# Two 64-row half tiles, one of each of two layers, placed next to each other on TensorE, with a new order of work on every engine

## What was changed

Tile 9 of half 0 in layers 1 and 2 (fields 9, 19, 29 and the empty 39, each with 32 of the 64 maps) and its weights become one tile of 64 rows for each layer. For that, the empty field 39 is filled with a copy of field 29, so that other tiles, whose rows of field 39 were padding, take over the pairs of field 29 that fall away. VectorE makes the two half tiles, `E1` on partitions 0 to 63 and `E2` on partitions 64 to 127 of a new buffer `zx`, with weights `wx` on the same partitions. TensorE multiplies `E2` of chunk c and right behind it `E1` of chunk c + 1, in fp32, into different PSUM banks. The split tiles stay 28 a chunk; the full plain tiles go from 19 to 17. The operations are cut anew and every engine's order is a new one.

```diff
+TWIN, TWIN_OF = 39, 29
-F1 = Op("plain", 1, 0, 8, 2)
-F4 = Op("plain", 2, 0, 0, 2)
-D5 = Op("plain", 2, 0, 7, 3)
+F1a = Op("plain", 1, 0, 5, 1)
+E1 = Op("half", 1, 0, 9, 1)
+F2a = Op("plain", 2, 0, 3, 1)
+F2b = Op("plain", 2, 0, 4, 3)
+E2 = Op("half", 2, 0, 9, 1)
...
+        wx = sb("wx", [P, S])
+        zx = sb("zx", [P, HALF_RING, N])
...
+        HALF_ROWS = (None, low_rows, high_rows)
+        def half_of(c, op):
+            return zx[HALF_ROWS[op.layer], (c + op.layer) % HALF_RING, :]
...
+                if op.kind == "half":
+                    if c >= HALF_RING:
+                        dve.wait_ge(used, USED_NO[op, c - HALF_RING] + 1)
+                    nc.vector.tensor_tensor(half_of(c, op), xa[low_rows, c % 2, op.tile0, :],
+                                            hb[HB_NO[op.layer, c, op.half] % HB_RING][low_rows, :], ALU.mult).then_inc(half_ready, 1)
+                    return
...
             for c in STEPS:
-                product(c, D2)
-                product(c, F2)
-                product(c, P3)
-                low(c, D2)
-                product(c, D3)
-                low(c, D3)
...
+                product(c, D1b)
+                product(c, P1c)
+                low(c, D1b)
+                product(c, D1c)
+                product(c, F1b)
+                sums01(c - 1)
+                low(c, D1c)
...
+                product(c, E2)
+                product(c, F2c)
+                product(c, P2c)
+                low(c, D2a)
+                product(c, F2d)
+                product(c + 1, D1a)
+                product(c + 1, P1a)
+                product(c + 1, E1)
+                product(c + 1, F1a)
+                low(c + 1, D1a)
+                product(c + 1, P1b)
...
-                if op.kind == "plain":
+                if op.kind == "half":
+                    if c == 0:
+                        pe.wait_ge(wx_loaded, 16)
+                    pe.wait_ge(half_ready, HALF_NO[op, c] + 1)
+                    last = nc.tensor.matmul(out, wx[HALF_ROWS[layer], :], half_of(c, op), start=first, stop=final)
+                elif op.kind == "plain":
...
+                matmuls(c, P2c)
+                matmuls(c + 1, D1a)
+                matmuls(c, E2)
+                matmuls(c + 1, E1)
+                matmuls(c + 1, P1a)
+                matmuls(c + 1, F1a)
...
+    Wp[TWIN] = Wp[TWIN_OF]
...
+        if op.kind == "half":
+            first = rows[:P // 2]
+            half = Wp[TILES * (first // (P // Q)) + op.tile0, (first + P // Q * op.half) % H]
+            continue
```

More of the change, by code:

```diff
@@ L52, in __init__ @@
         self.kind, self.layer, self.half, self.tile0, self.tiles = kind, layer, half, tile0, tiles
[L55 to L61, removed]
-F1 = Op("plain", 1, 0, 8, 2)
[L63 to L66, removed]
-F4 = Op("plain", 2, 0, 0, 2)
-P4 = Op("pool", 2, 0, 2, 3)
@@ L69 @@
-D4 = Op("dve", 2, 0, 5, 2)
-D5 = Op("plain", 2, 0, 7, 3)
[L71 to L84, removed]
+F0a = Op("plain", 0, 0, 0, 1)
+D0a = Op("dve", 0, 0, 1, 2)
+F0b = Op("plain", 0, 0, 3, 1)
+F0c = Op("plain", 0, 0, 4, 3)
+D1a = Op("dve", 1, 0, 0, 2)
+P1a = Op("pool", 1, 0, 2, 3)
@@ new lines @@
+F1a = Op("plain", 1, 0, 5, 1)
+P1b = Op("pool", 1, 0, 6, 3)
+D1b = Op("dve", 1, 1, 0, 2)
+P1c = Op("pool", 1, 1, 2, 3)
+D1c = Op("dve", 1, 1, 5, 2)
+F1b = Op("plain", 1, 1, 7, 3)
+E1 = Op("half", 1, 0, 9, 1)
+P2a = Op("pool", 2, 0, 0, 3)
+F2a = Op("plain", 2, 0, 3, 1)
+F2b = Op("plain", 2, 0, 4, 3)
+P2b = Op("pool", 2, 1, 0, 3)
+D2a = Op("dve", 2, 0, 7, 2)
+F2c = Op("plain", 2, 1, 3, 2)
+P2c = Op("pool", 2, 1, 5, 3)
+F2d = Op("plain", 2, 1, 8, 2)
+E2 = Op("half", 2, 0, 9, 1)
+L0_UV = {F0a: (1, 1), D0a: (1, 2), F0b: (0, 0), F0c: (0, 1)}
@@ new lines @@
+PRODUCTS = ((D1b, 0), (P1c, 0), (D1c, 0), (F1b, 0), (F0a, 1), (D0a, 1), (F0b, 1), (F0c, 1), (P2a, 0), (F2a, 0),
+            (F2b, 0), (P2b, 0), (D2a, 0), (E2, 0), (F2c, 0), (P2c, 0), (F2d, 0), (D1a, 1), (P1a, 1), (E1, 1),
+            (F1a, 1), (P1b, 1))
+CASTS = ((P1a, 0), (P1b, 0), (D1b, 0), (P1c, 0), (D1c, 0), (D0a, 1), (P2a, 0), (P2b, 0), (D2a, 0), (P2c, 0),
+         (D1a, 1))
+POOL_LOWS = ((P2c, -1), (P1a, 0), (P1b, 0), (P1c, 0), (P2a, 0), (P2b, 0))
+DVE_LOWS = ((D1b, 0), (D1c, 0), (D0a, 1), (D2a, 0), (D1a, 1))
@@ L86 @@
+MATMULS = ((P1c, 0), (F0a, 1), (F0b, 1), (F0c, 1), (D0a, 1), (F2b, 0), (F2a, 0), (P2a, 0), (F2c, 0), (P2b, 0),
+           (D2a, 0), (F2d, 0), (P2c, 0), (D1a, 1), (E2, 0), (E1, 1), (P1a, 1), (F1a, 1), (P1b, 1), (D1b, 1),
+           (F1b, 1), (D1c, 1))
 MAPS = ((2, 0, 0), (2, 1, 0), (1, 1, 1), (1, 0, 1))
-READS = ((3, "straight", 1, 2, 0, "summed"), ("straight", 3, 1, "summed", 0, 2))
+READS = ((3, 1, 0, "straight", 2, "summed"), ("straight", 1, 3, 0, 2, "summed"))
 STEPS = range(-3, CHUNKS + 3)
@@ L91 @@
 LAYER_OPS = [[op for op, _ in PRODUCTS if op.layer == layer] for layer in range(3)]
-SPLITS = [sum(op.tiles for op in ops if op.kind != "plain") for ops in LAYER_OPS]
+SPLITS = [sum(op.tiles for op in ops if op.kind in ("pool", "dve")) for ops in LAYER_OPS]
 PLAINS = [sum(op.tiles for op in ops if op.kind == "plain") for ops in LAYER_OPS]
@@ L102, in weight_places @@
             places[op], plain = plain, plain + op.tiles
-        else:
+        elif op.kind != "half":
             places[op], split = split, split + op.tiles
@@ L129 @@
 POOL_NO = numbered(PRODUCTS, ("pool",))
+HALF_NO = numbered(PRODUCTS, ("half",))
 DVE_NO = numbered(PRODUCTS, ("dve",))
@@ L133 @@
 DVE_LOW_NO = numbered(DVE_LOWS, ("dve",))
-USED_NO = numbered(MATMULS, ("plain", "pool", "dve"))
+USED_NO = numbered(MATMULS, ("plain", "pool", "dve", "half"))
 PLAIN_OP = {n: key for key, n in PLAIN_NO.items()}
@@ L138 @@
 CAST_OP = {n: key for key, n in CAST_NO.items()}
-PLAIN_RING, POOL_RING, SPLIT_RING, ACC_RING, HB_RING = 3, 2, 4, 2, 3
+PLAIN_RING, POOL_RING, SPLIT_RING, HALF_RING, ACC_RING, HB_RING = 3, 2, 4, 2, 2, 3
 PLAIN_TILES = max(op.tiles for op, _ in PRODUCTS if op.kind == "plain")
@@ L223, in build @@
         plain_ready = sem("plain_ready")
+        half_ready = sem("half_ready")
+        wx_loaded = sem("wx_loaded")
         split_product = sem("split_product")
@@ L255, in build @@
         MLP_AT.update({(CHUNKS - 3 + piece // 2, 1 + 2 * (piece % 2)): (BATCHES - 2, piece) for piece in range(T1 + 1)})
+        low_rows, high_rows = slice(0, H), slice(H, S)
+        HALF_ROWS = (None, low_rows, high_rows)
+        def half_of(c, op):
+            return zx[HALF_ROWS[op.layer], (c + op.layer) % HALF_RING, :]
         MAPS_READ = ("straight", max(range(Q), key=READS[0].index)), ("straight", max(range(Q), key=READS[1].index))
@@ L311, in products_done @@
                         sp.wait_ge(plain_ready, PLAIN_NO[op, c] + 1)
+                    elif op.kind == "half":
+                        sp.wait_ge(half_ready, HALF_NO[op, c] + 1)
                     else:
@@ L335, in _ @@
                 sp.dma_start(wp[n][:], io[f"w{n}"][:, SPLITS[n]:]).then_inc(wp_loaded[n], 16)
+            sp.dma_start(wx[:], io["wx"]).then_inc(wx_loaded, 16)
             sp.wait_ge(xt_copied, 1)
@@ L396, in _ @@
             for c in STEPS:
-                low(c - 1, P6)
-                low(c, P1)
-                low(c, P2)
+                low(c - 1, P2c)
+                low(c, P1a)
+                low(c, P1b)
                 if c >= 0:
                     gather(c + 3, range(0, 1))
-                low(c, P3)
+                low(c, P1c)
                 if c >= 0:
                     gather(c + 3, range(1, 9))
-                low(c, P4)
+                low(c, P2a)
                 if c >= 0:
                     gather(c + 3, range(9, 10))
-                low(c, P5)
+                low(c, P2b)
         @block.vector
@@ L492, in _ @@
             for c in STEPS:
-                product(c, D2)
-                product(c, F2)
-                product(c, P3)
-                low(c, D2)
-                product(c, D3)
-                low(c, D3)
-                product(c + 1, FC)
-                product(c + 1, D0)
-                sums2(c - 1)
[L502 to L519, removed]
+                product(c, D1b)
[5 more added lines that the diff above has]
+                low(c, D1c)
+                product(c + 1, F0a)
+                product(c + 1, D0a)
+                sums2(c - 1)
+                low(c + 1, D0a)
+                product(c + 1, F0b)
+                product(c + 1, F0c)
+                product(c, P2a)
+                product(c, F2a)
+                product(c, F2b)
+                product(c, P2b)
+                product(c, D2a)
+                product(c, E2)
[9 more added lines that the diff above has]
+                product(c + 1, P1b)
         @block.tensor
@@ L601, in _ @@
             for c in STEPS:
-                matmuls(c, P3)
-                matmuls(c + 1, FC)
+                matmuls(c, P1c)
+                matmuls(c + 1, F0a)
                 if (c, 1) in MLP_AT:
@@ L606, in _ @@
                     mlp(*MLP_AT[c, 1])
```

(72 more changed lines are left out.)

## What the kernel has to compute

```python
e = stack([tbl_f[ids[:, f]] for f in range(39)], axis=1)      # 1024 x 39 x 16
h, outs = e, []
for i, S in enumerate([128, 128, 128]):
    Wr = W[i].reshape(39, h.shape[1], S)                      # h has 39, 64, 64 fields
    out = relu(einsum('bfd,bgd,fgs->bsd', e, h, Wr) + b[i][None, :, None])
    if i != 2:
        h, direct = out[:, :64], out[:, 64:]
    else:
        direct = out
    outs.append(direct)
z = concatenate(outs, axis=1).sum(axis=-1)                    # 1024 x 256
h = concatenate([z, dense_ctx], axis=1)                       # 1024 x 272
h = maximum(h @ W_top1 + b_top1, 0)
h = maximum(h @ W_top2 + b_top2, 0)
y = h @ W_top3
```

## The kernel as it stood

| what | before |
|---|---|
| median of the runs | 1278.39 us |
| the profiled execution's own time | 1278.98 us |
| its span, mean granted TensorE clock | 1277.2 us, 0.995 |
| busy: TensorE, VectorE | 1216.6 us (95%), 1129.9 us (88%) |
| busy: ScalarE, GpSimd | 774.3 us (61%), 1009.3 us (79%) |
| VectorE: product of two tiles (128x1024) into `zp`, mean | 1.214 us |
| chain that ended last, TensorE's share | 73% |
| DMA over the span | 143.63 MB, mean 112 GB/s |

### Its profile

One profiled execution on the slowest core, in us unless ns is written; L12 is line 12 of the kernel. 1 busy time (PEld: TensorE's weight loads), 2 busy tenths in 40 slices (PEclk: granted clock), 3 DMA queues, 4 the chain that ended last, 5 costly groups with the idle time before them and its releaser, 6 DMA issues.

```text
span 1277.2 us, 12917 instructions
## 1 busy us (share of the span) xinstructions
PE 1216.6 (95%) x4188; PEld 776.4 (61%) x4188; DVE 1129.9 (88%) x869; ACT 774.3 (61%) x903; POOL 1009.3 (79%) x519
## 2 busy tenths in 40 slices
PE   0599999999999999999999999999999999999988
PEld 0266666666666666666666666666666666666555
DVE  1599999999999999999999999999999998998963
ACT  1366566676655667665657766566766565675652
POOL 7588888888888888888888888888888888883543
PEclk9899999999999999999999999999999999999998
DMA  6775666655566665556765555666545667554400
GB/s 164 154 152 105 123 136 133 116 102 106 107 119 132 134 119 98 100 105 122 136 134 109 93 109 103 131 136 126 107 95 100 119 133 133 116 105 97 87 0 1
DMA packets 79214, 143.63 MB, mean 112 GB/s; under 512 B 45474, under 2 KB 50842, under 8 KB 74923
## 3 DMA queue, kind: packets, MB, share of 16 engines
q1 hardware_dynamic: 68019, 139.62, 54.5%
q0 software_dynamic: 10240, 2.64, 2.2%
q10 hardware_dynamic: 888, 0.55, 0.3%
HBM read 138.50 MB, written 4.26 MB: 112 GB/s over the span
## 4 chain that ended last, share of the span: by engine, by line
PE 73%; ACT 2%; POOL 1%; issue 1%; DVE 0%; ACTq 0%
PE acc L557 32%; PE acc L568 13%; PE acc L569 13%; PE acc L570 13%; POOL zl L382 1%; ACT hb L674 1%; PE misc L592 1%; PE misc L587 1%; PE misc L586 1%; ACT zh L671 1%; PE misc L588 0%; PE misc L533 0%; PE misc L596 0%; ACT r L674 0%; DVE zp L449 0%
## 5 line engine op out<-in xcount | busy, mean ns | idle before, releaser
L382 POOL TENSOR_TENSOR zl<-zs,zh 128x1536 fp32r<-128x1536 f32 x192 | 670.3, 3499 | 160.6 <-ACT zh L671 159.7
L557 PE MATMUL acc<-zp,wp 128*128 128x512 f32 (+1 forms) x1216 | 565.9, 600 | 29.1 <-DVE zp L449 19.5
L568 PE MATMUL acc<-zh,ws 128*128 128x512 f32 (+1 forms) x896 | 419.2, 468 | 9.6 <-DVE zl L466 7.5
L372 POOL DMA_INDIRECT xg<-in_table,index x320 | 337.4, 1055 | 84.2 <-issue 79.2
L557 PEld LDWEIGHTS acc<-zp,wp 128*128 128x128 f32 (+1 forms) x1216 | 229.3, 192 | 242.8 <-issue 211.6
L569 PE MATMUL acc<-zl,ws 128*128 128x512 f32 (+1 forms) x896 | 354.6, 396 | 0.0
L570 PE MATMUL acc<-zh,ws 128*128 128x512 f32 (+1 forms) x896 | 354.2, 395 | 0.0
L454 DVE TENSOR_TENSOR zs<-xa,hb 128x1536 f32<-128x1536 f32 x192 | 335.9, 1749 | 19.8 <-issue 19.2
L671 ACT CAST zh<-zs 128x1536 fp32r<-128x1536 f32 x192 | 283.0, 1474 | 111.5 <-DVE zs L454 110.8
L674 ACT ACTIVATE hb<-acc,bias 32x512 f32<-32x512 f32 (+1 forms) x384 | 248.5, 647 | 148.4 <-PE acc L570 133.9
L671 ACT CAST zh<-zd 128x1024 fp32r<-128x1024 f32 (+1 forms) x160 | 162.2, 1014 | 198.9 <-DVE zd L459 152.9
(11 more groups left out here) (50 smaller groups left out, 147.2 us busy)
## 6 DMA issues: line engine op xcount, KB each, us to landing
xa<-x_rows SPq DMA_DIRECT2D x124, 640.0 KB, 17.4
ly<-x_rows SPq DMA_DIRECT2D x93, 320.0 KB
lx<-x_rows SPq DMA_DIRECT2D x93, 160.0 KB
xg<-in_table,index POOLq DMA_INDIRECT x320, 5.3
x_rows<-xt SPq DMA_DIRECT2D x64, 40.0 KB, 1.7
xa<-x_rows SPq DMA_DIRECT2D x8, 320.0 KB, 7.4
wt<-in_wt SPq DMA_DIRECT2D x2, 512.0 KB, 23.0
xa<-in_w SPq DMA_DIRECT2D x1, 960.0 KB, 6.9
```

The costliest lines, as they stand in the source:

```text
L372: nc.gpsimd.indirect_dma_start(xg[:, c % K, m, :], None, io["table"], bass.IndirectOffsetOnAxis(index[:, c, m:m + 1].bitcast(U32), 0)).the ...
L382: nc.gpsimd.tensor_tensor(zl[:, slot, 0:op.tiles], zs[:, POOL_NO[op, c] % POOL_RING, 0:op.tiles], zh[:, slot, 0:op.tiles].bitcast(F32), AL ...
L557: last = nc.tensor.matmul(out, wp[layer][:, at + j, :], zp[0:rows, n % PLAIN_RING, j, :], start=(first and j == 0), stop=(final and j == o ...
L568: nc.tensor.matmul(out, low, zhj, start=(first and j == 0), stop=False)
```

## On the chip

Faster: a run takes 0.72% less time than it did.

The changed kernel takes 1268.76 us (1267.88 to 1271.12, four runs) against 1278.29 us (four runs): the ratio is 0.9928, 95% interval 0.9911 to 0.9945, or 9.5 us less. The profiled execution's span fell from 1277.2 to 1266.1 us, its granted clock from 0.995 to 0.991.

A forecast was written before the change was run, and what follows sets the result against it. TensorE was taken to bound the kernel: 1278 - 14 (half-tile pair) + 5 (given back) = 1269 us, brought to 1268 us by the chance of better overlap. Range 1252 to 1284 us; faster 0.66.

The forecast's parts named there:

- TensorE bounds the kernel: Between 600 and 800 us TensorE is busy all 200.00 us, so its savings count until VectorE becomes the limit.
- A full plain tile costs 0.86 us: On TensorE, a plain fp32 tile is two passes of 0.43 us; the change removes two tiles (1.72 us) a chunk.
- only E2's second pass meet E1's first: On TensorE, likelier case: the half-tile pair costs three passes, 1.29 us, saving 0.43 us a chunk, 14 us over 32.
- the less likely case: On TensorE, both half tiles run fully side by side, costing 0.86 us a chunk; this saves 27 us.
- The change of shape: On TensorE, changing array shape for the half tiles costs 0.1 to 0.3 us a chunk, giving back 3 to 9 us.
- the gain of 9 us in the sum: Whole kernel: 14 us saved by the half-tile pair, less 5 us added back, in 1278 - 14 + 5 = 1269 us.
- the 5 us of the sum: Amount added back in 1278 - 14 + 5, where shape changes on TensorE were to return 3 to 9 us.
- The fill and drain: Start and end of the kernel: left as they are, within a few microseconds.
- VectorE was given 0.3 us a chunk more: VectorE: two more instructions a chunk at about 0.15 us each, some 0.3 us; it stays under TensorE, but closer.
- The new order was to take waits from VectorE's subtractions: VectorE: more work between a product and its subtraction should take waits from the subtraction; no size given.
- The strongest way to the other side: On TensorE, halves run one after the other and shape changes cost 0.3 us: 1288 us; slower was given 0.22.

## Review

### Why the prediction came near, and which of its steps failed

The main cause: the two half tiles lie on different rows of the array and both of their passes run at the same time. TensorE spends 1.27 us a chunk on them in place of the 1.72 us of two full tiles, and it is the engine that bounds the kernel. With full tiles in the same new order the kernel took 1278.38 us, against 1277.88 us for the kernel before the change measured beside it and 1268.76 us with the half tiles. With the halves one behind the other on the same rows it took 1293.6 us, with another matmul between them 1306.42 us.

The forecast said 1268 us and 1268.76 us were measured. Its direction and its reason are sound; that the two numbers lie within 1 us of each other is luck, as two steps on the block of half tiles were wrong in opposite directions and a loss at the start and the end of the kernel stood in the sum with nothing.

- TensorE bounds the kernel, so what it saves counts. Right. From 600 to 800 us it was busy for 200.00 of 200 us before and after, and the period of a chunk fell from 37.65 to 37.21 us, within 0.01 us the 0.45 us that the block saves.
- A full plain tile costs 0.86 us. Right: two of them in the new order took 1.72 us.
- The forecast had only E2's second pass meet E1's first, because the passes would start in order: three passes, 1.29 us. Wrong. Two passes start together and the other two 0.53 us later, and a second pair added behind the first cost 0.86 us. The halves overlap fully, two rounds of 0.43 us. The forecast had named this as the less likely case. The Trainium skill's page "TensorE: Matmul & The Clock Gate", Part 3, says that matmuls placed on different tiles of the array run concurrently. The trace agrees, with both first passes started within 0.04 us, and here both passes of an fp32 matmul take part.
- The change of shape was put at 0.1 to 0.3 us a chunk, from a 16-row piece of the MLP. Too small: it is 1.27 - 0.86 = 0.41 us. The forecast had read 0.29 us from the piece and put only 0.16 us into its sum, and the reading itself was short: it began at the piece's first start. The full passes before that piece end at 708.31 us and it starts at 708.41; with these 0.10 us it costs 0.39 us extra, close to the 0.41 us. One half tile multiplied alone cost 1.26 us, more than a full tile. The Trainium skill's page "TensorEngine Tiling (Array Packing)", "Key Properties", says that changing the tiling mode drains TensorE. A cost of 0.41 us once per block, whether two or four rounds are in it, is in line with that; no run shows the draining itself.
- Together these two errors cancel in part: the forecast took 1.29 + 0.16 = 1.45 us a chunk for the block (0.16 is the 5 us of the sum over 32 chunks), 0.43 us too much for the passes and 0.25 us too little for the change of shape; 1.27 us were measured. So the gain of 9 us in the sum was too small: 13.2 us were gained between chunk 2 and 30.
- The fill and drain were left as they are, within a few microseconds. That allowance covers it, but the loss hides the larger gain: the fill to chunk 2 grew by 2.5 us, chunk 30 to 31 by 1.3 us, and the end shrank by 1.7 us, 2.1 us lost in all. This leaves 11.1 us between the profiled executions and 9.5 us between the medians, where 10 were forecast. Of the fill's 2.5 us the new order alone made 1.8: TensorE's wait before the first tile of layer 1 grew from 7.49 to 9.19 us. Most of that is ScalarE's order. It now writes five pieces of the maps before VectorE's first product of layer 1 starts, where it wrote three, and from its first piece to that product 3.80 us pass in place of 2.37. From that product to its subtraction the time hardly changed (4.00 us, before 3.93). The rest of the fill's loss goes with the half tile behind that wait, where the granted clock was 0.50 from 60 to 65 us, against 0.74 with full tiles.
- VectorE was given 0.3 us a chunk more. Right for the work: the products of layers 1 and 2 that were cut anew cost 0.27 us a chunk more, and a one-tile or half-tile product 0.67 us. Its busy time stayed at 35.2 to 35.3 us a chunk all the same, since the first one-tile product of layer 0, whose record holds a wait that ends with GpSimd's subtraction, went from 1.45 to 0.96 us. The new order was to take waits from VectorE's subtractions. It did: between 600 and 1000 us the wait for ScalarE before those of layers 1 and 2 went from 16.9 us to 0.0, but the idle time before the three-tile products for GpSimd rose from 5.1 to 17.6 us. VectorE did not become the limit.
- The strongest way to the other side, halves that run one after the other, is what the kernel with both halves on the same rows shows: 1293.6 us, against the 1288 us named for it.

What stays open: why this one product of VectorE waits for GpSimd's subtraction when others run beside it, and how the half tiles and the clock hang together. In the fill, moving the half tile away from the wait brought the full pace back 2.5 us sooner. Near the end, no half tile stands within 10 us of the wait at 1160 us (the last one is at 1133.87), and yet the kernel with full tiles kept its clock there and the changed one did not; that the half tiles are the cause of this second loss is not shown.

### What to carry to other kernels

Two half-height matmuls are worth pairing only when they are neighbours in the queue and on different rows: then they cost here two passes of 0.43 us plus 0.41 us for leaving and re-entering the full shape, and one alone costs 1.26 us against 0.86 us for a full tile. Mind the ends of the kernel, where a half tile has no partner. Put more of them into one block where there are more, since the second pair costs 0.86 us and the shape is changed once. Price a change of shape from the end of the full matmul before to the normal pace behind, and keep half tiles away from a long wait of TensorE where that costs nothing: in this kernel's fill the full clock was back sooner so, seen in one profiled execution of each order.

### What was not expected of the hardware

Both passes of the two fp32 matmuls pair up, although each matmul is recorded as two passes. A VectorE record can hold a wait: one product of 0.68 us is recorded with up to 1.98 us and then ends 0.56 us behind GpSimd's subtraction. And behind a 9.2 us wait the clock stayed low longer the more half-tile passes came next: granted 0.97 from 65 to 70 us in the changed kernel, 1.00 with full tiles, and still 0.50 with the half tiles issued twice, here in the stage table of that last kernel:

```profile
60.00:65.00 5.00, 5.00 (x8) 1.81 (x7) 4.71 (x5) 3.47 (x3) 4.43 (x3) 0.50 1.09 163
65.00:70.00 5.00, 5.00 (x12) 3.31 (x11) 1.89 (x3) 1.01 (x1) 4.82 (x3) 0.50 1.07 192
```
